# Second-layer projections from split operands in three one-pass products, with a changed threshold search and a gate-weight split on GpSimd

### What does this kernel compute?

```python
# second layer, attention (after a layer norm); x is [8, 384, 256]
q = (x[:, :, 128:] @ Wq)          # [.., 16 heads x 64]
k = (x[:, :, 128:] @ Wk)          # [.., 4 heads x 64]
v = (x[:, :, :128] @ Wv)          # [.., 4 heads x 64]
# then rotation of q, scores with a position bias, softmax with 1 in the divisor, @ Wo

# second layer, experts (after a layer norm); T = 3072 tokens
probs = softmax(x @ router_gate); topw, topi = top_k(probs, 2)
gates = zeros((T, 8)).at[arange(T)[:, None], topi].set(topw / topw.sum(-1))
top_g, tok_idx = top_k(gates.T, 960)
xe = x[tok_idx]
h = silu(xe @ gate_w) * (xe @ up_w)
out = scatter_add(tok_idx, (h @ down_w) * top_g)
```

### Which lines change?

- The second layer's weights are split once (upper part by ScalarE, lower part by VectorE) in the last unit before they are needed. The transposed norm is split for every image: ScalarE copies both halves rounded, VectorE subtracts these from the banks.
- Queries, keys and values come from three one-pass products each: upper by upper, upper by lower, lower by upper.
- The search: the summing matmul takes rounded one-pass operands; in the first 11 of 15 steps the comparison also counts the winners through its accumulator, and one operation makes the next candidates.
- GpSimd makes the lower part of the first expert's gate weights, ahead of its wait for the gather.
- The filling matmuls (`stay_warm`) are placed differently: 12 and 3 new ones around the last norm's transposes, 24 instead of 55 after the slots, 5 new ones before the first expert's products.

```diff
@@ TensorE
-                        product(sec, i, f"v1_{t}", [(xTa[:, 0, P * t:P * (t + 1)], wv1[:])], KV1 * HD1)
+                        product(sec, i, f"v1_{t}", [(x[:, 0, P * t:P * (t + 1)], w[:])
+                                                    for x, w in ((xs_hi, wv1_hi), (xs_hi, wv1_lo), (xs_lo, wv1_hi))], KV1 * HD1)
...
                 def norm_second():
                     if k.s1p:
-                        pe.wait_ge(second_loaded, 48)
                         transposed(sec, i, "lnB", xh_a,
                                    lambda t: pe.wait_ge(norm_ready[LN_ATTN1], at(img_2, NT, t + 1)))
 
                 def second_queries(m):
                     if k.s1p:
-                        taken(sec, i, "lnB1")
-                        product(sec, i, f"q1_{m}", [(wq1[:, m].rearrange("p s d -> p (s d)"), xTa[:, 1, :])], S)
+                        taken(sec, i, "lnB0", "lnB1")
+                        if k is U_SEVEN:
+                            pe.wait_ge(second_split, 1)
+                        product(sec, i, f"q1_{m}", [(w[:, m].rearrange("p s d -> p (s d)"), x[:, 1, :])
+                                                    for w, x in ((wq1_hi, xs_hi), (wq1_hi, xs_lo), (wq1_lo, xs_hi))], S)
 
                 def second_keys(m):
                     if k.s1p:
-                        taken(sec, i, "lnB1")
-                        product(sec, i, f"k1_{m}", [(wk1[:, P * m:P * (m + 1)], xTa[:, 1, :])], S)
+                        taken(sec, i, "lnB0", "lnB1")
+                        product(sec, i, f"k1_{m}", [(w[:, P * m:P * (m + 1)], x[:, 1, :])
+                                                    for w, x in ((wk1_hi, xs_hi), (wk1_hi, xs_lo), (wk1_lo, xs_hi))], S)
...
             by_group_half(0)
+            stay_warm(12)
             transposed(EPI, 0, "lnE", x_moe, lambda t: pe.wait_ge(norm_ready[LN_MOE], NT * (B - 1) + t + 1))
+            stay_warm(3)
             router_products(EPI, 0)
...
-                mm(ps[7][0:GROUPS, 0:STEPS], const_cols("same_expert")[0:GROUPS, :], cnt[:], start=True, stop=True) \
+                mm(ps[7][0:GROUPS, 0:STEPS + 1], same_r[:], cnt[:], start=True, stop=True) \
                     .then_inc(counts_taken, 1)
...
-            stay_warm(55)
+            stay_warm(24)
...
             rows_transposed(ROUTE, 0, 0, (0,))
+            stay_warm(5)
             gates(EXPERT0, 0, 0, {2: lambda: rows_transposed(ROUTE, 0, 0, (1,)), SLOTS_AT: other_slots})
@@ ScalarE
                 def edge_sizes(hf):
+                    if k is U_SIX and hf == 0:
+                        act.wait_ge(second_loaded, 48)
+                        nc.scalar.copy(wq1_hi[:], wq1[:])
+                        nc.scalar.copy(wk1_hi[:], wk1[:])
+                        nc.scalar.copy(wv1_hi[:], wv1[:]).then_inc(second_upper, 1)
...
                 def take_second():
                     if k.s1p:
-                        ln_affine(sec, i, "lnB0", xTa[:, 0, :])
+                        for c in range(DC):
+                            banks.wait_filled(act, sec, f"lnB{c}", i)
+                            nc.scalar.copy(xs_hi[:, c, :], ps[banks.bank(sec, f"lnB{c}")][:, 0:S]).then_inc(xs_upper, 1)
@@ VectorE
                 def edge_sum(hf):
+                    if k is U_SIX and hf == 0:
+                        dve.wait_ge(second_upper, 1)
+                        for raw, hi, lo in ((wq1, wq1_hi, wq1_lo), (wk1, wk1_hi, wk1_lo), (wv1, wv1_hi, wv1_lo)):
+                            last = tt(lo[:], raw[:], hi[:].bitcast(F32), ALU.subtract)
+                        last.then_inc(second_split, 1)
...
                 def take_second():
                     if k.s1p:
-                        ln_affine(sec, i, "lnB1", xTa[:, 1, :])
+                        for c in range(DC):
+                            dve.wait_ge(xs_upper, at(img_2, DC, c + 1))
+                            bank = banks.bank(sec, f"lnB{c}")
+                            tt(xs_lo[:, c, :], ps[bank][:, 0:S], xs_hi[:, c, :].bitcast(F32), ALU.subtract) \
+                                .then_inc(freed[bank], 1)
...
+            v.memset(cnt[:].bitcast(F32), 0.0)
+            v.tensor_copy(same_r[:], const_cols("same_expert")[0:GROUPS, :])
...
                 last.then_inc(counts_ready, 1)
-                if r > 0:
+                step = 1 << (GATE_BITS - 2 * r - 2)
+                if r > EXACT:
                     tt(thr[:], thr[:], best[:], ALU.bitwise_or)
+                elif r > 0:
+                    stt(thr[:], wins[:], float(4 * step), thr[:], ALU.mult, ALU.add)
...
                 dve.wait_ge(counts_taken, r + 1)
+                if r < EXACT:
+                    ts(won_f[:], ps[7][0:GROUPS, 0:STEPS], float(CAP), 0.0, ALU.is_ge, ALU.add, accum_out=wins[:])
+                    then()
+                    stt(cand[:], wins[:].to_broadcast([GROUPS, STEPS]), float(step), ahead[:], ALU.mult, ALU.add)
+                    then()
+                    continue
                 stt(won[:], ps[7][0:GROUPS, 0:STEPS], float(CAP), bits[:, r, :], ALU.is_ge, ALU.mult)
...
-            gate_lowers(0)
@@ GpSimd
             g.memset(old[:], 0.0).then_inc(rows_cleared, 1)
             pool.wait_ge(rows_cleared, 1)
+            pool.wait_ge(gate_upper, 1)
+            for w, raw in ((gate_w, gate_raw), (up_w, up_raw)):
+                last = g.tensor_tensor(w[:, 1].rearrange("p c n -> p (c n)"), raw[:],
+                                       w[:, 0].rearrange("p c n -> p (c n)").bitcast(F32), ALU.subtract)
+            last.then_inc(gate_split, 1)
             pool.wait_ge(gates_stored, 16)
             pool.wait_ge(first_index, 1)
```

More of the change, by code:

```diff
@@ L63 @@
 SEARCH = GATE_BITS // 2
+EXACT = (GATE_BITS - 8) // 2
 GROUPS = 12 * E
@@ L393, in early_fusion_kernel @@
         xh_a = sb("xh_a", [P, NT, D])
+        (xs_hi,), _ = region(offsets["top"], ("xs_hi", [P, DC, S], F32R))
         xTa = sb("xTa", [P, DC, S])
@@ L405, in early_fusion_kernel @@
         assert second_end <= first_end
+        (wq1_lo, wk1_lo, wv1_lo), _ = region(second_end - 4 * (8 * 2 * HD1 + 2 * KV1 * HD1), ("wq1_lo", [P, 8, 2, HD1], F32R),
+                                             ("wk1_lo", [P, KV1 * HD1], F32R), ("wv1_lo", [P, KV1 * HD1], F32R))
         offsets["top"] = first_end
@@ L413, in early_fusion_kernel @@
         bqkv, bo_r, b2_r, bf2_r = rows[:, 0:768], rows[:, 768:1024], rows[:, 1024:1280], rows[:, 1280:1536]
+        band_start = offsets["top"]
         band = sb("band", [P, 2, 3, P])
@@ L423, in early_fusion_kernel @@
         work_start = offsets["top"]
+        (wq1_hi, wk1_hi), part_end = region(band_start, ("wq1_hi", [P, 8, 2, HD1], F32R), ("wk1_hi", [P, KV1 * HD1], F32R))
+        assert part_end <= mlp_start
+        (xs_lo, wv1_hi), part_end = region(mlp_end, ("xs_lo", [P, DC, S], F32R), ("wv1_hi", [P, KV1 * HD1], F32R))
+        assert part_end <= work_start
         xr = sb("xr", [P, NT, D])
@@ L489, in early_fusion_kernel @@
         end_r = end_e + 4 * 8 * E * TILES
-        (sel_eq, scan, earlier, hot_code, kinds, by_group, at_least, cand, ahead, won, thr, best, cnt, thr_rows,
-         want, gts_tok, code, col_i, row_i, low_i, first_i, first_f, first_row, first_col), first_part_end = region(
+        (sel_eq, scan, earlier, hot_code, kinds, by_group, at_least, cand, ahead, won, thr, best, wins, won_f, cnt, thr_rows,
+         same_r, want, gts_tok, code, col_i, row_i, low_i, first_i, first_f, first_row, first_col), first_part_end = region(
             end_r, ("sel_eq", [P, 2, E * TILES], F32), ("scan", [P, 2, E * TILES], F32), ("earlier", [P, 2, E * TILES], F32),
@@ L495, in early_fusion_kernel @@
             ("cand", [GROUPS, STEPS], I32), ("ahead", [GROUPS, STEPS], I32), ("won", [GROUPS, STEPS], I32),
-            ("thr", [GROUPS, 1], I32), ("best", [GROUPS, 1], I32), ("cnt", [GROUPS, STEPS], F32),
-            ("thr_rows", [GROUPS, P], F32), ("want", [P, E], F32),
+            ("thr", [GROUPS, 1], I32), ("best", [GROUPS, 1], I32), ("wins", [GROUPS, 1], F32), ("won_f", [GROUPS, STEPS], F32),
+            ("cnt", [GROUPS, STEPS + 1], F32R),
+            ("thr_rows", [GROUPS, P], F32), ("same_r", [GROUPS, GROUPS], F32R), ("want", [P, E], F32),
             ("gts_tok", [P, TILES, E], F32), *[(n, [P, 2 * TILES], I32) for n in ("code", "col_i", "row_i", "low_i")],
@@ L561, in early_fusion_kernel @@
         second_loaded = sem("second_loaded")
+        second_upper = sem("second_upper")
+        second_split = sem("second_split")
+        xs_upper = sem("xs_upper")
         route_loaded = sem("route_loaded")
```

### Where does the old version spend its time?

How to read it: one execution, slowest core, us unless ns; L and a number is a source line. 1 busy time by engine, 2 the same in 40 slices (tenths; PEclk the granted TensorE clock), 3 DMA queues, 4 the chain that set the end, 5 groups by cost and what they waited for, 6 DMA issues and landing times.

```text
span 1927.6 us, 33422 instructions
## 1 busy us (share of the span) xinstructions
PE 1783.2 (93%) x11132; PEld 1422.5 (74%) x11132; DVE 1231.2 (64%) x4053; ACT 964.0 (50%) x2658; POOL 544.5 (28%) x763
## 2 busy tenths in 40 slices
PE   4788999999998999899999999981999999999997
PEld 2455677786866767577777777761889998999896
DVE  6677677776867666667676777657664445444452
ACT  1355657575666756656656665630133334233431
POOL 2241433424242311111111111110425334534431
PEclk8687999999999999999999999995899999999998
DMA  6111010101101010002101110012213221222210
GB/s 208 39 36 64 1 62 1 61 9 53 38 8 58 2 34 16 20 21 73 34 2 34 34 34 26 2 42 68 86 45 121 94 73 42 82 79 66 63 40 21
DMA packets 74242, 90.99 MB, mean 47 GB/s; under 512 B 16523, under 2 KB 64310, under 8 KB 74072
## 3 DMA queue, kind: packets, MB, share of 16 engines
q1 hardware_dynamic: 61464, 67.88, 10.8%
q0 software_dynamic: 9472, 16.77, 3.1%
q10 hardware_dynamic: 3136, 4.21, 0.6%
HBM read 71.00 MB, written 25.00 MB: 50 GB/s over the span
## 4 chain that ended last, share of the span: by engine, by line
PE 74%; issue 10%; DVE 6%; POOL 2%; ACT 2%; DMA 2%; POOLq 1%; DVEq 1%; SPq 1%; ACTq 0%
PE bank L1576 17%; PE bank L1017 17%; PE bank L1591 9%; PE bank L965 6%; PE bank L1000 6%; PE bank L949 6%; PE bank L921 2%; PE bank L1176 2%; PE bank L1039 2%; PE bank L976 1%; PE bank L901 1%; DVE probs L2253 1%; PE bank L922 1%; DVE at_least L2860 1%; POOLq L3070 1%
## 5 line engine op out<-in xcount | busy, mean ns | idle before, releaser
L1699 ACT ACTIVATE probs<-probs,nmax 128x128 f32<-128x128 f32 (+2 forms) x768 | 381.0, 501 | 62.6 <-DVE nmax L2253 62.4
L965 PE MATMUL bank<-cst,probs 128*128 128x128 f32 x1536 | 235.1, 280 | 17.0 <-ACT probsT L1707 9.1
L965 PEld LDWEIGHTS bank<-cst,probs 128*128 128x128 f32 x1536 | 182.6, 143 | 65.2 <-issue 25.7
L1576 PE MATMUL bank<-xeT,gate_w 128*128 128x480 f32 x768 | 189.1, 382 | 1.6 <-issue 1.6
L1576 PE MATMUL bank<-xeT,up_w 128*128 128x480 f32 x768 | 187.8, 380 | 0.0
L2395 DVE COPY probsT<-bank 128x384 f32<-128x384 f32 x256 | 141.1, 551 | 68.3 <-PE bank L965 67.1
L1591 PE MATMUL bank<-down_w,hT 128*120 128x256 f32 x1536 | 181.3, 280 | 0.0
L1591 PEld LDWEIGHTS bank<-down_w,hT 128*120 128x120 f32 x1536 | 179.9, 181 | 0.1
L3010 DVE TENSOR_TENSOR prod<-bank,sil 128x480 f32<-128x480 f32 x128 | 84.0, 656 | 147.8 <-PE bank L1576 132.0
L3113 POOL COPY rinv<-rowsum 128x384 f32<-128x384 f32 x80 | 40.9, 511 | 485.1 <-DVE o1T L2275 292.9
L1707 ACT COPY probsT<-bank 128x384 f32<-128x384 f32 x256 | 121.7, 476 | 111.3 <-PE bank L965 102.4
(11 more groups left out here) (321 smaller groups left out, 3357.2 us busy)
## 6 DMA issues: line engine op xcount, KB each, us to landing
gate_raw<-in_L_ffn_gate_w SPq DMA_DIRECT2D x8, 1024.0 KB
up_raw<-in_L_ffn_up_w SPq DMA_DIRECT2D x8, 1024.0 KB
down_raw<-in_L_ffn_down_w SPq DMA_DIRECT2D x8, 1024.0 KB, 5.7
img<-in_x SPq DMA_DIRECT2D x8, 768.0 KB
residual_rows<-x SPq DMA_DIRECT2D x8, 384.0 KB, 2.5
residual_rows<-h_in SPq DMA_DIRECT2D x8, 384.0 KB, 3.6
xr<-residual_rows SPq DMA_DIRECT2D x8, 384.0 KB, 4.3
hr<-residual_rows SPq DMA_DIRECT2D x8, 384.0 KB, 3.6
```

The source lines that it names most:

```text
L965: last = tr(ps[bank][:, P * q:P * (q + 1)], probs[:, n % 4, SEG[t] + P * j:SEG[t] + P * (j + 1)], ident)
L1576: last = mm(ps[bank][:, 0:HALF], w[:, wp, c, P * m:P * (m + 1)], xeT[:, xp, c, HALF * hf:HALF * (hf + 1)], start=(c == 0 and k == 0), stop ...
L1699: last = f(p, p, ACT.Exp, bias=nmax[:, n % 4, t:t + 1], scale=-1.0, accum_out=rowsum[:, where, t:t + 1])
```

### What were the times without the change?

| what | before |
|---|---|
| median of three runs | 1924.7 us (1924.65 to 1927.76) |
| the profiled execution, its own time | 1929.46 us |
| its span in the trace | 1927.6 us |
| TensorE matmul, busy | 1783.2 us (93%) |
| VectorE, busy | 1231.2 us (64%) |
| ScalarE, busy | 964.0 us (50%) |
| GpSimd, busy | 544.5 us (28%) |
| mean granted clock of TensorE | 0.952 |

### What was predicted before the run?

TensorE was taken to set the end in the second layer's units, and a serial chain the threshold search. Projections 10 - 2, search 4.7, gather 4, router 1: 18 us saved, so 1907 us, range 1898 to 1915.

### What happened to the run time?

About level: a run takes 0.26% less time than it did.

The changed kernel takes 1923.59 us (median of 18 runs, 1919.72 to 1927.06) against 1929.04 us of the kernel before, timed beside it: a ratio of 0.9974 with an interval of 0.9965 to 0.9982, or 5 us saved. The forecast was 18 us, from 1924.7 us (the median of three runs) to 1907 us, with a range up to 1915 us. The 18 runs put the kernel before 4.3 us higher than those three; moved up by as much, the range would still end at 1919 us.

A forecast was written before the change was run, and what follows sets the result against it.

The forecast's parts named there:

- GpSimd doing it during the search: First expert's gate split moved from VectorE to GpSimd, so the next expert's weight load comes before the gather: 4 us gained.
- strongest way to the other side: GpSimd's subtractions hold back the gather by 20 us or more, handover stalls each image 1 us: about 1932 us; slower 0.04.
- The gather: Gather after the threshold search: the next expert's weight load no longer runs into it, 4 us gained.
- The search: Fifteen-step threshold search: one TensorE pass fewer per step (3 us), accumulator replacing a reduction in eleven (1.7 us): 4.7 us.
- The projections: Second-layer query, key and value products in one-pass form: 12 us for eight images, counted as 10; 2 us lost.
- Two turns and a score product cover it: Second-layer units: norm copies and subtractions, over 1 us later, stay hidden behind other work, except in the first unit.
- The units ahead of the steady ones: Early second-layer work: the first unit's exposed norm split plus the one-time weight splits, 2 us lost.
- The router: Around the router: shorter idle at a lowered clock, 1 us gained.

The follow-up runs named there:

- Both parts alone: Kernel before with only the search, `stay_warm` and gate-split lines: 0.9976; kernel before with only the second layer's split weights, split norm and one-pass products: 0.9993.

### Why was the prediction wrong?

The main cause: GpSimd's two subtractions stopped VectorE in the middle of the threshold search. They ran for 4.49 us each, and a 96x1 and a 96x3 operation of the search stood for 4.31 and 4.38 us until each had ended. With GpSimd filling zeros in place of subtracting (the lower part of that product is left out) the search fell from 41.84 to 33.62 us and the kernel to 0.9915 of the time before, against 0.9974; with the subtractions back on VectorE the search took 33.61 us. Of what the change gained, 8.2 us was given back there. The Trainium skill has the rule, on its page SBUF — State Buffer, section "Who interferes with whom": a VectorE instruction with two SBUF inputs contends with a GpSimd instruction that reads SBUF, not with one that only writes it, and the loser waits for the whole instruction. The trace agrees: 4.31 us of standstill behind a subtraction, 0.15 us during a fill.

The second cause: the one-pass projections of the second layer, put in alone, gave 1.4 us where 8 were forecast. Their products became as much cheaper as forecast, but a good part of that turned into waits, and the first units lost more than they were to lose.

Point by point:

- "GpSimd doing it during the search" was taken as free: GpSimd is idle then. This step failed. The forecast's strongest way to the other side had GpSimd's subtractions in it too, but holding back the gather; the gather was not held back, the search was. The move cost more than it bought: 8.2 us against 5.25.
- The gather was forecast to gain 4 us. It gained 5.25 us: with the split put back on VectorE, and all else as changed, the stretch from slots to the first transpose took 14.49 us against 9.24. The mechanism was right: with the split on VectorE the chain of waits has 7.05 us of DMA there, with the early one 3.42.
- The search was forecast to gain 4.7 us by itself. It gained 5.2 us (38.82 to 33.62 us) once nothing stopped it.
- The projections were forecast to gain 10 us and lose 2. This step failed too. Alone they measured 0.9993 of the kernel before (0.9982 to 1.0004), 1.4 us. The price was right: a query product was forecast at 0.52 us against 0.645 and took 0.53 against 0.65 in the chain of waits; a value product was to save 0.08 us and saved 0.07. What was sized too small is the waits: of 1.5 us a unit the sum left 0.25 us to them. The steady unit's products took 1.3 us less, and 0.5 us of that was lost: 0.23 us ahead of the first query, and 0.23 us more at the transposes of the divisors, for GpSimd's copy. So the unit fell by 0.81 us.
- "Two turns and a score product cover it", the later copies and subtractions of the split norm: not quite. VectorE's second subtraction of the norm ended at 1078.31 us in one steady unit, and TensorE, 0.23 us idle, started the query at 1078.41. All six of the units from the third on have this wait.
- The units ahead of the steady ones were given 2 us of loss, against some 2.5 us that their two images were to gain. Between the last first-layer norm copy and the third second-layer one the new projections took 279.2 to 282.6 us in four traces, the old ones 277.0 and 278.3: 1 to 6 us lost in all. There TensorE is not always what ends the waits: its busy share from 780 to 800 us was 16.61 of 20 us before. TensorE's clock differed too: the two old traces and the shortest new one have the same 10.2 us at half clock in this stretch and differ by 1 to 2 us, while the two of 282.6 us have 13.7 and 17.1 us of it. How much of the loss is the change's own was not settled.
- The router was forecast to gain 1 us by a higher clock. Its twelve products fell from 2.72 us at 0.5 of full clock to 1.49 us at full clock.

Both parts alone, 0.9976 and 0.9993, make 0.9969 together, which agrees with the 0.9974 measured. That the kernel with fills gained 17 us, near the forecast's 18, is luck: the projections alone gave 1.4 us of their 8, and 2.8 us behind the gather, where the clock differed, are in it that nobody had counted.

### What carries over to other kernels?

Work given to an idle GpSimd is not free while VectorE runs a serial chain: look whether GpSimd's instruction reads SBUF and whether VectorE's small ones take two SBUF inputs, and put the one where the other has none. A saving per product is worth its sum only while TensorE stays what everything waits for: here the products of a unit took 1.3 us less, and 0.5 us of that became waits for VectorE and GpSimd, which had been in time before. And when a price is read off single records, check it in the chain of waits: the first pass looked 0.08 us too long, and the row of matmuls around it lost nothing.

### What did the runs show of the hardware?

- For 128 rows and 384 columns, at full clock, one fp32 product took 0.65 us in the chain of waits and three one-pass matmuls 0.53 us, also between fp32 transposes; for 256 columns 0.43 and 0.36 us.
- A one-pass matmul behind an fp32 transpose started 0.03 us after it, where one transpose followed another after 0.11 us, so the 0.26 us from its start to the next start (384 columns; 0.175 us behind a one-pass matmul) hold 0.08 us of the transpose. After 0.23 us of idle it was 0.25 us as well; what takes the time there was not settled.
- A fill on GpSimd lets VectorE's operations with two SBUF inputs through, but not every operation: in the changed kernel, during the fill of `old` from 1302.31 for 1.80 us, a 128x3 operation with one tensor input took 1.45 us.

```profile
1302.31 1.80 POOL L3295 MEMSET old<- 128x2048 f32 x1
...
1302.59 0.18 DVE L2379 TENSOR_TENSOR r_a<-r_b,kv 128x24 f32<-128x24 f32 x1
1302.69 1.45 DVE L2380 TENSOR_SCALAR kv<-kv 128x3 f32<-128x3 f32 x1
```

The kernel before has this wait as well (1.38 us in its chain). The Trainium skill, on the same page and section, names `tensor_scalar` among the operations that can enter a two-port mode, in which they contend with GpSimd and whichever issued later is blocked; the trace agrees with 1.45 us.
